# A graph layer's kernel: two engines' waits for their own last instruction become drains of the engine

## The chip, the cores and the metric

The kernel runs on one core of a Trainium2 chip. The metric is the time of one execution on the device in microseconds (us); lower is better. TensorE, VectorE, ScalarE, GpSimd (POOL) and SyncE (SP) each work through an instruction stream of their own and meet at semaphores, which are counters.

## What is computed

A relational graph layer with 6250 nodes of 128 features, 106250 edges sorted by target node, and 40 edge types. For each node and each type the features of the source nodes are summed, each sum is multiplied by its type's matrix, and the result is scaled, passed through one more matrix, and normalised:

```python
seg = edge_dst * r + edge_type
S = jax.ops.segment_sum(h[edge_src], seg, num_segments=n * r).reshape(n, r, d)
cnt = jax.ops.segment_sum(jnp.ones(edge_src.shape, h.dtype), seg, num_segments=n * r).reshape(n, r)
agg = jnp.einsum('nrd,rdf->nf', S, relation_weights) + cnt @ rFeatures
h = agg * norm                      # norm = deg ** -0.5
h = jax.nn.relu(h + h @ loop_weight)
x = _layernorm(x + h)
```

## The kernel before

The edges are cut into 831 tiles of 128; 17 tiles stand for one block, and there are 49 blocks of 128 target nodes. In the names below i is the block, k the tile in the block (0 to 16) and t = 17 i + k. The loop `step` is written out for each engine alike, so the order of work on an engine is the order in its own `step`.

What happens to one tile, in order:

- POOL gathers the 128 source rows of the tile from DRAM into `rows` (L520). It waits for TensorE's counter `tile_done`, because 17 tiles share the buffers.
- VectorE writes the one-hot `hot` (L818) seven tiles ahead: for each edge, which of 12 target columns and 40 types it belongs to.
- TensorE takes tiles in pairs. It waits until both one-hots are there and until the PSUM banks are free, which is told by `added` (L289, a helper that waits for a counter). Six banks serve in turn, so a tile waits for the addition some six tiles before it. Then it runs one small matmul for each tile (L1048) and two large ones for each tile (L1056) into the bank, and raises `tile_done` by 2 after the second tile of a pair.
- ScalarE copies 11 of the 12 columns of all 41 groups from the bank into `ring` in SBUF (L616), at a start column that it takes from a register. It raises `copied`.
- VectorE adds the first column to what stands in `ring` (L950), and raises `added`.

Between these, TensorE multiplies finished blocks of `ring` by the type matrices (L1068), VectorE merges and clears parts of `ring` (L886, L897, L912), makes further one-hots (L831, L838) and runs the norm of an older block in small steps spread over k (`finish`: L852 at k = 6, L857 at k = 7, L861 at k = 8, each issued behind the addition and the one-hot of that k), and ScalarE makes small copies (L631, L635, L658) and roots.

Windows of neighbouring tiles lie over each other in `ring`. So ScalarE's copy t waits for ScalarE's own copy t - 1 (`at_least(act, copied, t)`) beside the wait for TensorE, and VectorE's addition t waits for VectorE's own addition t - 1 (`at_least(dve, added, t)`) beside the waits for the copy and for the issued gathers. In the compiled program a wait rides on an instruction that follows it, or has an instruction of its own: ScalarE waits for its own copy in an instruction at L289 and for TensorE in the register operation at L616; VectorE waits for its own addition and the gathers in one instruction at L949, and for the copy in the register operation at L950.

Of the kernel before, what the change touches and what calls it, by code (L numbers as in the profile page):

```python
# [118 lines left out]
def build(nc, x, src_main, src_rest, dst_main, dst_rest, type_main, type_rest, r_features, relation_w, loop_w, out):  # L119
    with ExitStack() as ctx:  # L120
# [8 lines left out]
        def sem(name):  # L129
            return ctx.enter_context(nc.semaphore(name))  # L130
# [141 lines left out]
        copied = sem("copied")  # L272
        added = sem("added")
# [12 lines left out]
        def at_least(eng, s, v):  # L286

            if not isinstance(v, int) or v > 0:
                eng.wait_ge(s, v)  # L289

        def known(i, low):

            return not isinstance(i, int) or i >= low
# [18 lines left out]
        def tiles_of(i):  # L312

            return min(TPB, USED - i * TPB) if isinstance(i, int) else TPB
# [17 lines left out]
        def pair_ahead(i, k, by):  # L332

            j = k // 2 + by
            return (i, j) if j < GROUPS else (i + 1, j - GROUPS)
# [42 lines left out]
        def window(eng, regs, i, k):  # L378

            if k == 0:  # L380
                for reg in regs:
                    eng.free_register(reg)
                regs[:] = [eng.alloc_register(f"{eng.engine.name}_pos{i}_{n}") for n in range(TPB)]
                eng.load(regs, pos[0:1, i * POS:i * POS + TPB])  # L384
            return eng.snap(regs[k], donate=True, min_val=0, max_val=SEGS * SEG - WIN)
# [175 lines left out]
        def _(act):  # L561
# [22 lines left out]
            def high(i, j):  # L584

                at, whole = pair_rows(i, j)
                for k in range(at.start, at.stop):
                    act.wait_ge(gathered[k], (i + 1) * 16)
                nc.scalar.copy(rows[:, at, 0], whole).then_inc(high_done, 1)
# [6 lines left out]
            def step(i, tiles, sums, late, fin):  # L596
                if tiles and isinstance(i, int):
                    act.wait_ge(pos_ready, 16)
                for k in range(TPB):
                    if tiles and k < tiles_of(i):  # L600
                        t = i * TPB + k
                        if k % 2 == 0:
                            ahead, j = pair_ahead(i, k, HIGH_AHEAD)
                            if isinstance(ahead, int) and ahead < PLAIN_BLOCKS:
                                high(ahead, j)
                        if k == 0:
                            if isinstance(i, int) and i == 0:
                                act.wait_ge(ring_zero, len(CLEARS))
                            if known(i, 2):
                                act.wait_ge(cleared, i - 1)  # L610
                        if isinstance(i, int) and k in HIGH_AT.get(i, ()):
                            stage_high_part(stage_of(STAGE_BUFS, HIGH_AT, i, k))
                        start = window(act, regs, i, k)
                        act.wait_ge(tile_done, t + 1)
                        at_least(act, copied, t)
                        nc.scalar.copy(ring[:, :, bass.ds(start + 1, WIN - 1)],  # L616
                                       win_ps[bank_of(t)][:, :, 1:WIN]).then_inc(copied, 1)
                    if fin and tiles and k == FIN_TILE:
                        copy_fin(i - 3, fin_ps(i - 3))
                    if fin and tiles and not known_less(i, LAST) and k == FIN_LAST_TILE:  # L620
                        copy_fin(LAST - 2, fin_ps(LAST - 2))
                    if late and k == 8:
                        c = i - 2
                        if known(i, 3):
                            act.wait_ge(merged, i - 2)
                        at_least(act, fin_done, c)
                        if not tiles or not known(i, 3):
                            act.wait_ge(copied, min(i * TPB, USED))
                            act.wait_ge(added, min(i * TPB, USED))
                        s = seg_start(act, c)  # L630
                        nc.scalar.copy(cnt_sb[:], ring[:, R, bass.ds(s, BLOCK)] if not isinstance(s, int) else  # L631
                                       ring[:, R, s:s + BLOCK]).then_inc(agg_ready, 1)
                    if late and k == (SUMS_LATE - 1 if known_less(i, LAST) else LAST_LATE):
                        act.wait_ge(sums_done, i - 1)
                        nc.scalar.copy(agg_sb[:], sums_of(i - 2)).then_inc(agg_ready, 1)  # L635
                    if fin:
                        c = i - 3
                        if k == 5:
                            act.wait_ge(ln, c * LN_STEPS + 1)
                            nc.scalar.sqrt(deg_root[:], deg[:]).then_inc(rooted, 1)  # L640
                        if k == 10 and known_less(i, BLOCKS + 2):
                            act.wait_ge(ln, c * LN_STEPS + 4)
                            nxt = x[(c + 1) * P:min((c + 2) * P, N), :] if isinstance(c, int) else x[
                                bass.ds((c + 1) * P, P), :]
                            act.dma_start(x_blk[0:nxt.shape[0], :], nxt).then_inc(x_blk_loaded, 16)
                        if k == 12:
                            act.wait_ge(ln, c * LN_STEPS + 7)
                            nc.scalar.sqrt(var_root[:], var_eps[:]).then_inc(rooted, 1)
                        if k == 16:
                            act.wait_ge(ln, (c + 1) * LN_STEPS)  # L650
                            to = out[c * P:min((c + 1) * P, N), :] if isinstance(c, int) else out[bass.ds(c * P, P), :]
                            act.dma_start(to, out_sb[0:to.shape[0], :]).then_inc(stored, 16)  # L652
# [76 lines left out]
        def _(dve):  # L729
# [184 lines left out]
            def step(i, tiles, sums, late, fin):  # L914
                c = i - 3
                for k in range(TPB):
                    if sums and known(i, 2) and k == SAFE:
                        merge(i, tiles)
                    if tiles and k < tiles_of(i):
                        t = i * TPB + k  # L920
                        if k % 2 == 0:
                            ahead, j = pair_ahead(i, k, LOW_AHEAD)
                            if isinstance(ahead, int) and ahead < PLAIN_BLOCKS:
                                low(ahead, j)
                        if k == 3:
                            one_hot_nodes(i, 1)
                        if k == 4:
                            one_hot_types(i, 1)
                        if k == 11 and known_less(i, LAST):
                            one_hot_nodes(i + 1, 0)  # L930
                        if k == 12 and known_less(i, LAST):
                            one_hot_types(i + 1, 0)
                        if k in (6, 7) and isinstance(i, int) and i == 1:
                            clear_first(k)
                        if k == 13 and known(i, 1) and known_less(i, LAST):
                            clear_head(i)
                        if k == 14 and known(i, 1) and known_less(i, LAST):
                            clear_tail(i)
                        if isinstance(i, int) and k in LOW_AT.get(i, ()):
                            stage_low_part(stage_of(STAGED_BEFORE, LOW_AT, i, k))  # L940
                        start = window(dve, regs, i, k)

                        dve.wait_ge(copied, t + 1)
                        at_least(dve, added, t)
                        if k == 0 and known(i, 2):
                            dve.wait_ge(cleared, i - 1)
                        a = ring[:, :, bass.ds(start, 1)]
                        last = min(t + max(BEHIND, LEAD - t // LEAD_STEP), USED - 1)
                        dve.wait_ge(gather_issued, gathers_through(last))  # L949
                        nc.vector.tensor_tensor(a, a, win_ps[bank_of(t)][:, :, 0:1], ALU.add).then_inc(added, 1)  # L950
                        if known_less(t + AHEAD, USED):
                            one_hot(t + AHEAD, (t + AHEAD) % HOTS)
                    if fin:
                        finish(c, k)
# [257 lines left out]
```

## Time and profile before

| | |
|---|---|
| median of 3 runs | 1335.29 us (1333.6 to 1340.13) |
| profiled execution | 1333.25 us, its span 1331.4 us |
| TensorE matmul busy | 1052.3 us, 79% of the span |
| VectorE busy | 714.0 us, 54% |
| ScalarE busy | 519.7 us, 39% |
| POOL busy | 821.7 us, 62% |
| mean granted TensorE clock | 0.915 |

Busy time counts what an engine's own units do; waits, register operations and drains are the sequencer's and are not counted (a q behind an engine's name marks them). A matmul's end is modelled. In the list of waits an idle stretch is put down to what ended it; "remote" and "issue" stand where the profile shows no releaser on this core.

### The profile page before, as it was taken

To read this page: it belongs to the slowest core of one execution; us is meant where nothing else is said; L and a number is where in the kernel's file an instruction comes from. 1 tells how busy PE (TensorE), PEld (TensorE's weight loads), DVE (VectorE), ACT (ScalarE), POOL (GpSimd) and SP (SyncE) were. 2 spreads that over 40 slices of the span, in tenths; PEclk is the share of its full clock that TensorE was granted. 3 is DMA by queue.
4 is the path that set the end of the run, shared out by engine and by line. 5 is a ranking of instruction groups with operands and counts; after the bars stand their busy time and mean duration, and the time that the engine had idled before them with its cause. 6 is when DMAs were issued, how large, how long until landed. Compare 5 with 4: busy or idle time off the path is not lost. (4 is left out here: it accounts for less than half of the span.)

```text
span 1331.4 us, 23328 instructions
## 1 busy us (share of the span) xinstructions
PE 1052.3 (79%) x6713; PEld 922.5 (69%) x6713; DVE 714.0 (54%) x2570; ACT 519.7 (39%) x1119; POOL 821.7 (62%) x846
## 2 busy tenths in 40 slices
PE   2288778887887787888888877888888888788888
PEld 1167677766776676777777766877776777767777
DVE  6285555555555554555555554555555554555554
ACT  3164333433343333343333433433443343344332
POOL 7626666666666666666666666666666666666650
PEclk9988998989889989899898889888999898989889
DMA  7523333333333333333333333333333333333320
GB/s 242 176 99 87 98 92 89 88 91 92 88 93 89 94 88 93 92 90 91 98 90 91 91 91 93 88 97 92 90 89 92 95 89 92 96 90 94 88 83 15
DMA packets 66240, 127.04 MB, mean 95 GB/s; under 512 B 15828, under 2 KB 38446, under 8 KB 66110
## 3 DMA queue, kind: packets, MB, share of 16 engines
q0 software_dynamic: 39056, 105.51, 27.6%
q1 hardware_dynamic: 13022, 13.65, 3.2%
q10 hardware_dynamic: 14032, 6.35, 1.7%
q8 instruction: 56, 0.92, 0.3%
q14 instruction: 74, 0.61, 0.1%
HBM read 115.85 MB, written 9.60 MB: 94 GB/s over the span
## 5 line engine op out<-in xcount | busy, mean ns | idle before, releaser
L520 POOL DMA_INDIRECT rows<-x_parts,src x780 | 769.0, 986 | 448.7 <-issue 202.4
L616 ACT COPY ring<-win_ps 128x451 f32 x831 | 465.8, 561 | 728.2 <-remote 328.8
L1068 PEld LDWEIGHTS agg_ps<-ring,w 128*128 128x128 f32 x3936 | 609.6, 206 | 151.1 <-issue 100.0
L1068 PE MATMUL agg_ps<-ring,w 128*128 128x128 f32 x3936 | 633.8, 291 | 82.4 <-issue 79.0
L1056 PE MATMUL win_ps<-hot,rows 128*128 128x480 f32 x1662 | 613.3, 454 | 37.4 <-issue 33.2
L950 DVE TENSOR_TENSOR ring<-ring,win_ps 128x41 f32 x831 | 186.7, 225 | 589.9 <-ACT ring L616 464.4
L818 DVE TENSOR_SCALAR hot<-iota,key_f 128x480 fp32r<-128x480 f16 x831 | 391.9, 472 | 4.0 <-issue 3.3
L1056 PEld LDWEIGHTS win_ps<-hot,rows 128*128 128x128 f32 x1662 | 278.8, 207 | 54.2 <-issue 47.8
L1048 PEld LDWEIGHTS win_ps<-hot_node,hot_type 128*128 128x128 bf16 x831 | 76.0, 103 | 158.2 <-issue 109.6
L1048 PE MATMUL win_ps<-hot_node,hot_type 128*128 128x12 bf16 x831 | 88.6, 172 | 122.1 <-DVE ring L950 52.5
L527 POOL DMA_INDIRECT raw<-x,src x51 | 50.9, 998 | 21.4 <-issue 14.3
L838 DVE TENSOR_TENSOR hot_type<-iota,typ_f 128x320 bf16<-128x320 f16 x98 | 49.7, 508 | 0.0
L1094 PE MATMUL win_ps<-loop,agg_sb 128*128 128x128 f32 x96 | 26.1, 356 | 7.8 <-issue 7.8
L886 DVE TENSOR_TENSOR ring<-ring 128x492 f32<-128x492 f32 x48 | 31.9, 665 | 0.0
L897 DVE COPY ring<-zeros 128x492 f32<-128x492 f32 x47 | 30.9, 658 | 0.0
L912 DVE COPY ring<-zeros 128x492 f32<-128x492 f32 x47 | 30.4, 648 | 0.0
L1093 PEld LDWEIGHTS win_ps<-ones,cnt_sb 128*128 128x128 f32 x96 | 20.6, 215 | 12.9 <-issue 9.9
L831 DVE TENSOR_TENSOR hot_node<-iota,rel_f 128x96 bf16<-128x96 f16 x98 | 25.3, 258 | 0.4 <-issue 0.4
L658 ACT COPY fin_sb<-win_ps 128x129 f32<-128x129 f32 x48 | 13.0, 271 | 28.5 <-remote 26.4
L1094 PEld LDWEIGHTS win_ps<-loop,agg_sb 128*128 128x128 f32 x96 | 18.0, 225 | 8.5 <-issue 8.5
L1093 PE MATMUL win_ps<-ones,cnt_sb 128*128 128x1 f32 x96 | 15.3, 219 | 8.1 <-issue 8.0
L867 DVE TENSOR_SCALAR y_mid<-y_sb,y_sum 128x128 f32<-128x128 f32 x49 | 15.4, 315 | 0.1
(89 smaller groups left out, 227.5 us busy)
## 6 DMA issues: line engine op xcount, KB each, us to landing
rows<-x_parts,src POOLq DMA_INDIRECT x780
x_parts<-x_out SPq DMA_DIRECT2D x6, 512.0 KB
x_parts<-ring SPq DMA_DIRECT2D x6, 512.0 KB
out<-out_sb ACTq DMA_DIRECT2D x48, 64.0 KB
x_blk<-x ACTq DMA_DIRECT2D x47, 64.0 KB
w<-relation_w SPq DMA_DIRECT2D x8, 320.0 KB
x_in<-x SPq DMA_DIRECT2D x6, 256.0 KB
ring<-x SPq DMA_DIRECT2D x6, 256.0 KB
```

Of the source, the lines that this page charges most:

```text
L520: pool.indirect_dma_start(rows[0:n, k].rearrange("p c d -> p (c d)").bitcast(F32), None, x_parts, bass.IndirectOffsetOnAxis(ap=src[0:n, t: ...
L527: pool.indirect_dma_start(raw[:, t % RAW], None, x, bass.IndirectOffsetOnAxis(ap=src[:, t:t + 1], axis=0), engine_sem=gather_issued).then_ ...
L616: nc.scalar.copy(ring[:, :, bass.ds(start + 1, WIN - 1)], win_ps[bank_of(t)][:, :, 1:WIN]).then_inc(copied, 1)
L818: nc.vector.tensor_scalar(hot[:, buffer], iota[:], key_f[:, column(t)], None, ALU.is_equal).then_inc(hot_ready, 1)
L838: nc.vector.tensor_tensor(hot_type[:, at, 0:R], iota[:, 0:R].unsqueeze(1).to_broadcast([P, n, R]), typ_f[:, ts].unsqueeze(2).to_broadcast( ...
L886: nc.vector.tensor_tensor(ring[:, :, bass.ds(head, WIN)], ring[:, :, bass.ds(head, WIN)], ring[:, :, bass.ds(tail + BLOCK, WIN)], ALU.add) ...
L950: nc.vector.tensor_tensor(a, a, win_ps[bank_of(t)][:, :, 0:1], ALU.add).then_inc(added, 1)
L1048: nc.tensor.matmul(banks[bank_of(n)][:, R * WIN:COLS * WIN], hot_type[:, n % TPB], hot_node[:, n % TPB], start=True, stop=True)
L1056: ins = nc.tensor.matmul(banks[bank_of(t)][:, 0:R * WIN], of[:, part], hot[:, t % HOTS], start=False, stop=(part == PARTS - 1), skip_group ...
L1068: ins = nc.tensor.matmul(sums_of(c), w[:, r, :], ring[:, r, bass.ds(seg, BLOCK)], start=(r == 0), stop=(r == COLS - 1))
L1093: nc.tensor.matmul(ps[:, D:D + 1], cnt_sb[:], ones[:, 0:1], start=True, stop=True)
L1094: nc.tensor.matmul(ps[:, 0:D], agg_sb[:], loop[:], start=True, stop=True).then_inc(fin_done, 1)
```

## The change

Ahead of ScalarE's copy and VectorE's addition, the wait for the engine's own last instruction is taken out, and a drain of the engine is put in, in front of the wait for the other engine. All other waits, and the order of everything else, stay.

```diff
                         start = window(act, regs, i, k)
+                        act.drain()
                         act.wait_ge(tile_done, t + 1)
-                        at_least(act, copied, t)
                         nc.scalar.copy(ring[:, :, bass.ds(start + 1, WIN - 1)],
                                        win_ps[bank_of(t)][:, :, 1:WIN]).then_inc(copied, 1)
...
                         start = window(dve, regs, i, k)
 
+                        dve.drain()
                         dve.wait_ge(copied, t + 1)
-                        at_least(dve, added, t)
                         if k == 0 and known(i, 2):
                             dve.wait_ge(cleared, i - 1)
```

## Rows read from the trace of the kernel before

**Rows 1.** Busy time, share and instructions of each engine; span and mean granted clock.

```profile
PE 1052.3 (79%) x6713; PEld 922.5 (69%) x6713; DVE 714.0 (54%) x2570; ACT 519.7 (39%) x1119; POOL 821.7 (62%) x846
...
core 0: 1331.4 us, clock 0.915
```

**Rows 2.** Waits of the whole span: who waited for whom, us in total, times, longest.

```profile
DVE ring L950 <- ACT ring L616: 464.4, 192, 5.9
ACT ring L616 <- remote: 328.8, 84, 14.7
ACT ring L616 <- PE win_ps L1056: 236.7, 112, 6.5
...
ACT ring L616 <- ACT ring L616: 64.4, 359, 0.9
...
PE win_ps L1048 <- DVE ring L950: 52.5, 44, 3.5
```

**Rows 3.** Sequencer instructions by line: count, duration ns min/median/max, first and last start.

```profile
L289 ACTq EVENT_SEMAPHORE  x928: 17/17/17, 29.6 to 1315.1; - x186
...
L949 DVEq EVENT_SEMAPHORE  x831: 21/160/11289, 28.3 to 1309.7; - x167
...
L950 DVEq FUSED_REGOPS  x831: 46/46/46, 29.6 to 1310.3; - x167
```

**Rows 4.** VectorE's two drains, at the kernel's start and end, same columns.

```profile
L1197 DVEq DRAIN  x1: 10/10/10, 0.1 to 0.1; - x1
...
L120 DVEq DRAIN  x1: 40/40/40, 1331.0 to 1331.0; - x1
```

**Rows 5.** ScalarE by time, 733-740 us: start, us, instruction, idle time before and releaser.

```profile
733.46 0.58 ACT L616 COPY ring<-win_ps 128x451 f32 x1 [4.53 <-PE win_ps L1056]
734.21 0.54 ACT L616 COPY ring<-win_ps 128x451 f32 x1 [0.17 <-ACT ring L616]
...
735.55 0.27 ACT L635 COPY agg_sb<-agg_ps 128x128 f32<-128x128 f32 x1
735.71 0.55 ACT L616 COPY ring<-win_ps 128x451 f32 x1
```

**Rows 6.** VectorE by time in the same stretch.

```profile
734.17 0.22 DVE L950 TENSOR_TENSOR ring<-ring,win_ps 128x41 f32 x1 [4.39 <-ACT ring L616]
734.31 0.46 DVE L818 TENSOR_SCALAR hot<-iota,key_f 128x480 fp32r<-128x480 f16 x1
734.68 0.16 DVE L852 RECIPROCAL norm<-deg_root 128x1 f32<-128x1 f32 x1
734.88 0.23 DVE L950 TENSOR_TENSOR ring<-ring,win_ps 128x41 f32 x1
735.02 0.46 DVE L818 TENSOR_SCALAR hot<-iota,key_f 128x480 fp32r<-128x480 f16 x1
735.39 0.28 DVE L857 TENSOR_SCALAR h_sb<-fin_sb,norm 128x128 f32<-128x128 f32 x1
735.59 0.24 DVE L950 TENSOR_TENSOR ring<-ring,win_ps 128x41 f32 x1
735.73 0.47 DVE L818 TENSOR_SCALAR hot<-iota,key_f 128x480 fp32r<-128x480 f16 x1
736.11 0.30 DVE L861 TENSOR_TENSOR y_sb<-h_sb,x_blk 128x128 f32<-128x128 f32 x1
736.39 0.23 DVE L950 TENSOR_TENSOR ring<-ring,win_ps 128x41 f32 x1
```

**Rows 7.** TensorE's matmuls by time, 727-740 us.

```profile
728.27 0.68 PE L1056 MATMUL win_ps<-hot,rows 128*128 128x480 f32 x2
...
735.25 0.19 PE L1048 MATMUL win_ps<-hot_node,hot_type 128*128 128x12 bf16 x2 [1.19 <-DVE ring L950]
...
737.36 0.20 PE L1048 MATMUL win_ps<-hot_node,hot_type 128*128 128x12 bf16 x2
...
739.48 0.17 PE L1048 MATMUL win_ps<-hot_node,hot_type 128*128 128x12 bf16 x1
```

## The prediction

> **What bounds the kernel now.** Read the busy shares first [rows 1]. TensorE is busy for 79% of the span, VectorE for 54% and ScalarE for 39%, so no engine is full; TensorE comes nearest, at a mean granted clock of 0.915 [rows 1]. Next comes the list of waits [rows 2]. VectorE's longest wait is the window addition (L950) for ScalarE's copy (L616), 464.4 us in 192 stretches. ScalarE's longest are that copy's waits for TensorE's tiles, 328.8 us that the view puts down to no known engine ("remote") and 236.7 us to L1056, in 84 and 112 stretches. TensorE in turn waits for VectorE's addition, 52.5 us in 44 stretches. So the three engines stand in a ring: tile products, copy, addition, bank free, next tile products. Idle time of ScalarE and VectorE is idle time of the whole ring, and a step that gets longer on VectorE is free only while TensorE has other matmuls queued.
>
> The stretch from 733 to 740 us shows one turn of the ring [rows 5 to 7]. ScalarE's copy at 733.46 ends a wait of 4.53 us. VectorE's addition at 734.17 follows a wait of 4.39 us. Then copies and additions run one behind the other. TensorE, which had stopped for 1.19 us, starts its next pair of tiles at 735.25, 0.14 us after the end of the second addition of this run (734.88 + 0.23 = 735.11). Which tile is which follows from the code: L852, L857 and L861 are issued behind the additions k = 6, 7 and 8 of a block, and the single L1048 at 739.48 is k = 16, so the pair at 735.25 is k = 12 and 13, which needs the banks of k = 6 and 7, and the pair at 737.36 is k = 14 and 15, which needs those of k = 8 and 9.
>
> **ScalarE's side of the change.** The wait for its own counter is an instruction of its own today: 17 ns, then the register operation of 46 ns that also waits for the tile, then the copy [rows 3]. The end of one copy and the start of the next are 0.17 us apart when the tile is there already [rows 5], and all such gaps together are 64.4 us in 359 [rows 2]. The drain takes the place of that 17 ns instruction one for one. Drains on idle engines lasted 10 and 40 ns on VectorE [rows 4]; none in the trace of before stands behind a working engine. I take the gap as unchanged at 0.17 us, since in both forms the sequencer must learn that the copy has ended. It could shrink by half, 0.085 us, or grow by 0.085 us. A second effect is a loss: behind a small copy such as L635 the ring copy now starts before the small one has ended (735.55 + 0.27 = 735.82 against 735.71), and behind a drain it can't. That costs 0.11 + 0.17 = 0.28 us at this place. I cost it at nothing, because the copy that is moved (it would end at 736.54 in place of 736.26) feeds the addition k = 9, which by the next part comes at 737.11 anyway; without that cover it would be 0.28 us a block.
>
> **VectorE's side.** Today the sequencer waits for the previous addition in the instruction that also waits for the issued gathers (L949) [rows 3]. That wait ends when the previous addition ends, while the one-hot (L818) issued behind it is still running. So when the copy is there, the next addition is issued behind the running work and starts before that has ended: L950 at 735.59 beside L857, which ends at 735.39 + 0.28 = 735.67, an overlap of 0.08 us [rows 6]. The drain stands in front of all these waits. Behind it the sequencer reads neither the copy's counter nor the gathers' before the one-hot and whatever else was queued behind it have ended; then come a wait (21 ns at least), the register operation (46 ns) and the addition [rows 3]. Queued behind the drain are that addition and the next one-hot; TensorE's next pair waits for the one, ScalarE for neither. POOL's gathers wait for TensorE's tiles and not for VectorE, so no queue is passed.
>
> The price I call G: from the end of VectorE's last operation to the start of the addition. No row shows it. The nearest is ScalarE's 0.17 us [rows 5], which holds the same steps less one instruction; with a drain of 0.01 to 0.04 us on top [rows 4] I take G = 0.22 us. Lower end: the bare instructions, 10 + 21 + 46 ns = 0.08 us. Upper end: ScalarE's gap paid twice, 0.34 us. It can't lie below nothing if the drain waits for the engine; that it doesn't is a rival.
>
> The Trainium skill, "VectorE: DVE Perf Modes", section "The DRAIN you can't avoid", says that after every VectorE operation the next does not start until the pipe is empty, and that a semaphore on each operation costs nothing extra. By that alone a drain would take nothing away that VectorE still has. That would give rival 1; the overlap of 0.08 us in [rows 6] speaks against it here. The skill's "PSUM — Partial Sum Buffer", section "Engine vs sequencer instructions", says that "drain waits for the engine to go fully idle"; no row here shows that.
>
> Now the run of additions by hand [rows 6]. k = 6: VectorE had been idle for 4.39 us, the drain is long done, 734.17 stays. k = 7: the reciprocal ends at 734.68 + 0.16 = 734.84, plus G is 735.06, against 734.88: 0.18 later. k = 8: the one-hot starts 0.14 behind the addition and ends at 735.66, L857 starts 0.09 before that end and takes 0.28, so 735.85 + 0.22 = 736.07 against 735.59: 0.48 later. k = 9: by the same steps 736.68 for the one-hot, 736.89 for L861, and the addition at 737.11 against 736.39: 0.72 later. So 0.2 to 0.3 us are lost at every addition that doesn't follow an idle VectorE.
>
> What of it reaches TensorE [rows 7]: the pair k = 12, 13 starts 0.14 us behind the addition k = 7, without any spare time, so it comes 0.18 us later. The pair k = 14, 15 needs the addition k = 9, which ends at 736.62, and starts at 737.36: of those 0.74 us 0.14 is the least, 0.60 is spare. 0.72 - 0.60 = 0.12, less than the 0.18 that TensorE is late already. So this run costs 0.18 us.
>
> **The sum.** ScalarE waits for TensorE in 84 + 112 = 196 stretches [rows 2], which is the number of runs, 831 / 196 = 4.2 tiles each. 196 x 0.18 = 35 us. The profiled execution took 1333.25 us (span 1331.4 and 1.85 around it) and would take 1368; the median of the three runs is 1335.29, 2 us more. I predict 1370 us.
>
> With G = 0.08 the addition k = 7 comes only 0.04 us later, 196 x 0.04 = 8 us: 1343. For the other end see the second rival.
>
> **Rivals.** (1) Nothing to measure: the drain waits for less than I think, or TensorE's queue hides the delay. For it: TensorE stops for the addition in only 44 stretches [rows 2]; 44 x 0.04 = 2 us, 1337. Against it: the overlap above. Chance 0.14.
>
> (2) The whole lateness is carried on. TensorE's records at 728.27 (0.68 us long) end at 728.95, yet ScalarE sees that tile only at 733.46, 4.53 us of waiting [rows 5, 7]. If what holds it up is counted from the point where TensorE's sequencer passes its last wait for an addition, then the spare 0.60 us isn't spare, and each run hands on the lateness of its last addition. A run of 4.2 tiles ends at about k = 9 of the sample: 0.72 us, and in half of the runs 98 x 0.72 = 71 us: 1406. With G = 0.34 the same additions come 0.30, 0.72 and 1.08 later, 98 x 1.08 = 106 us: 1441. Chance of over 1400: 0.20.
>
> (3) Faster: ScalarE's pairs of copies close up. If the drain sees the copy's end sooner than the counter does, the gap of 0.17 us goes to 0.085, 359 times, 31 us on ScalarE. It decides from the point where VectorE's G is so small (0.08 or less) that ScalarE sets the pace, as today; then half of it, where TensorE waits without spare time, gives 16 us: 1319. For it: in today's run the additions follow the copies, not VectorE's own work, for k = 6 and 7. Against it: the same drain would have to be quick on one engine while the other loses its overlap. Chance 0.11.
>
> **How the numbers follow.** A measurement of this kernel can tell about 0.5%, 7 us. My forecast (some 1343 to 1400) has 0.55, rival 2 has 0.20, rival 1 has 0.14, rival 3 has 0.11. Slower by over 0.5%: 0.55 + 0.20 = 0.75; within: 0.14; faster: 0.11. The range goes from 1328, which takes in rival 1 and half of what lies below it, to 1430, short of rival 2's far end; about 2 in 10 lie outside.
>
> **What would show it.** Right: drain records of VectorE that last as long as the one-hot beside them, no L950 that starts before the end of the operation in front of it, a distance of about 0.22 us there, a smaller wait of L950 for L616 than 464.4 us, and more than 52.5 us of TensorE waiting for L950. The second copy of a pair still 0.17 us behind the first. Wrong: additions that still overlap (rival 1), a gap of ScalarE's copies well under 0.17 us with VectorE's additions still right behind them (rival 3), or TensorE late by more than its waits for L950 tell (rival 2).

## The result and the profile after

The changed kernel takes 1342.78 us in the median (1340.34 to 1346.6, 14 runs) against 1335.29 us before (1333.31 to 1340.13, 14 runs). The ratio is 1.0052, with a 95% interval of 1.0038 to 1.0065. The change costs 7.5 us; forecast were 35. The profiled execution took 1344.68 us, 11.4 us more than that of the kernel before.

Busy shares and span after, the lines that answer to [rows 1]:

```profile
PE 1059.2 (79%) x6713; PEld 925.0 (69%) x6713; DVE 772.0 (57%) x2570; ACT 527.6 (39%) x1119; POOL 831.3 (62%) x846
...
core 0: 1342.9 us, clock 0.919
```

The list of waits after, against [rows 2]:

```profile
DVE ring L950 <- ACT ring L616: 347.5, 249, 5.2
ACT ring L616 <- remote: 337.2, 81, 14.1
...
ACT ring L616 <- PE win_ps L1056: 190.2, 112, 4.8
ACT ring L616 <- issue: 179.4, 631, 11.4
...
PE win_ps L1048 <- DVE ring L950: 86.9, 86, 7.0
...
PE agg_ps L1068 <- issue: 40.8, 66, 1.2
```

Two lines matter. TensorE waits 86.9 us for the addition in 86 stretches, against 52.5 in 44: 34.4 us more. That this is so near the 35 us of the forecast's sum is luck: the sum took 0.18 us for each of 196 runs of tiles, and the rows show 42 stretches more. But TensorE's idle time ahead of L1068, for which the profile shows no releaser, was longer before. This is the group of that line in TensorE's lines of the kernel before (busy, mean ns, idle time in front, and what ended it):

```profile
L1068 PE MATMUL agg_ps<-ring,w 128*128 128x128 f32 x3936 | 633.8, 291 | 82.4 <-issue 79.0 <-DVE ring L950 0.9 <-DVE ring L886 0.2
```

79.0 us have become 40.8, 38.2 us less. What the one wait took, this idle time gave back: all of TensorE's idle time, span less busy time, is 279.1 us before and 283.7 after, only 4.6 us more.

The changed instructions themselves, by line (count, duration in ns as minimum/median/maximum, first and last start), against [rows 3]:

```profile
L614 ACTq DRAIN  x831: 8/561/1471, 25.3 to 1320.4; - x167
...
L943 DVEq DRAIN  x831: 19/771/9367, 25.4 to 1321.1; - x167
...
L949 DVEq EVENT_SEMAPHORE  x831: 21/21/50, 34.9 to 1321.5; - x167
```

VectorE's drain lasts 771 ns in the middle, longer than a one-hot, and the wait behind it (L949), 160 ns before, is down to its bare 21: the waiting has moved into the drain. VectorE by time in the changed kernel, against [rows 6]:

```profile
704.67 0.23 DVE L950 TENSOR_TENSOR ring<-ring,win_ps 128x41 f32 x1 [0.26 <-issue]
704.81 0.46 DVE L818 TENSOR_SCALAR hot<-iota,key_f 128x480 fp32r<-128x480 f16 x1
706.37 0.23 DVE L950 TENSOR_TENSOR ring<-ring,win_ps 128x41 f32 x1 [1.10 <-DMA rows<-x_parts,src]
706.51 0.46 DVE L818 TENSOR_SCALAR hot<-iota,key_f 128x480 fp32r<-128x480 f16 x1
707.22 0.23 DVE L950 TENSOR_TENSOR ring<-ring,win_ps 128x41 f32 x1 [0.26 <-issue]
```

No addition of this stretch starts beside the operation in front of it, and none in the whole trace; before, 452 of the 831 did. The one at 707.22 comes 0.26 us behind the end of the one-hot: this is the G of the prediction, taken there as 0.22. ScalarE by time, against [rows 5]:

```profile
700.35 0.58 ACT L616 COPY ring<-win_ps 128x451 f32 x1 [0.16 <-issue]
701.09 0.59 ACT L616 COPY ring<-win_ps 128x451 f32 x1 [0.16 <-issue]
```

The gap between copies is 0.16 us, 0.17 before.

### The profile page after: what moved, and what is told of

The parts are those of the page before. It is cut to its first block, busy times and chain, and to the rows that moved or that the text cites. A ratio compares the mean times of both kernels' runs of the same rounds, so it can differ in the third digit from the quotient of the medians.

```text
span 1342.9 us, 24113 instructions
## 1 busy us (share of the span) xinstructions
PE 1059.2 (79%) x6713; PEld 925.0 (69%) x6713; DVE 772.0 (57%) x2570; ACT 527.6 (39%) x1119; POOL 831.3 (62%) x846
## 4 chain that ended last, share of the span: by engine, by line
PE 43%; issue 18%; another core or an unknown queue 11%; ACT 9%; DVE 7%; ACTq 5%; DVEq 4%; POOL 4%; DMA 1%; SPq 0%; POOLq 0%
PE win_ps L1056 20%; PE agg_ps L1068 19%; ACT ring L616 8%; POOL rows L520 3%; DVEq L943 3%; DVE ring L950 2%; ACTq L614 2%; ACTq L384 2%; PE win_ps L1048 2%; DVE hot L818 1%; DMA rows<-x_parts,src 1%; PE win_ps L1094 1%; ACTq L616 1%; PE win_ps L1141 1%
## 5 line engine op out<-in xcount | busy, mean ns | idle before, releaser
L520 POOL DMA_INDIRECT rows<-x_parts,src x780 | 778.7, 998 | 449.8 <-issue 207.6
L616 ACT COPY ring<-win_ps 128x451 f32 x831 | 464.8, 559 | 708.7 <-remote 337.2
L1068 PEld LDWEIGHTS agg_ps<-ring,w 128*128 128x128 f32 x3936 | 608.2, 207 | 104.6 <-issue 54.3
L1068 PE MATMUL agg_ps<-ring,w 128*128 128x128 f32 x3936 | 626.3, 292 | 43.6 <-issue 40.8
L1056 PE MATMUL win_ps<-hot,rows 128*128 128x480 f32 x1662 | 615.5, 455 | 39.4 <-issue 37.5
L950 DVE TENSOR_TENSOR ring<-ring,win_ps 128x41 f32 x831 | 189.0, 227 | 548.0 <-ACT ring L616 347.5
L818 DVE TENSOR_SCALAR hot<-iota,key_f 128x480 fp32r<-128x480 f16 x831 | 412.8, 497 | 1.7 <-issue 1.7
L1056 PEld LDWEIGHTS win_ps<-hot,rows 128*128 128x128 f32 x1662 | 280.9, 209 | 50.5 <-issue 46.0
L1048 PEld LDWEIGHTS win_ps<-hot_node,hot_type 128*128 128x128 bf16 x831 | 69.6, 102 | 202.5 <-issue 143.8
L1048 PE MATMUL win_ps<-hot_node,hot_type 128*128 128x12 bf16 x831 | 88.3, 172 | 151.7 <-DVE ring L950 86.9
L648 ACT ACTIVATE var_root<-var_eps 128x1 f32<-128x1 f32 x46 | 9.3, 203 | 41.8 <-DVE var_eps L870 22.0
L640 ACT ACTIVATE deg_root<-deg 128x1 f32<-128x1 f32 x46 | 9.3, 203 | 27.1 <-issue 14.5
```

The source lines that it names most:

```text
L520: pool.indirect_dma_start(rows[0:n, k].rearrange("p c d -> p (c d)").bitcast(F32), None, x_parts, bass.IndirectOffsetOnAxis(ap=src[0:n, t: ...
L616: nc.scalar.copy(ring[:, :, bass.ds(start + 1, WIN - 1)], win_ps[bank_of(t)][:, :, 1:WIN]).then_inc(copied, 1)
L818: nc.vector.tensor_scalar(hot[:, buffer], iota[:], key_f[:, column(t)], None, ALU.is_equal).then_inc(hot_ready, 1)
L1048: nc.tensor.matmul(banks[bank_of(n)][:, R * WIN:COLS * WIN], hot_type[:, n % TPB], hot_node[:, n % TPB], start=True, stop=True)
L1056: ins = nc.tensor.matmul(banks[bank_of(t)][:, 0:R * WIN], of[:, part], hot[:, t % HOTS], start=False, stop=(part == PARTS - 1), skip_group ...
L1068: ins = nc.tensor.matmul(sums_of(c), w[:, r, :], ring[:, r, bass.ds(seg, BLOCK)], start=(r == 0), stop=(r == COLS - 1))
```

## The experiments

The theories at the outset. A: the additions get later as forecast, and pauses of TensorE take the lateness back. B: ScalarE wins back what VectorE loses. The four runs of this first part share their runs of the kernel before, 1335.79 us. Each later set has runs of its own of the kernel before, from 1334.68 to 1353.93 us, so sets are compared by their ratios.

**ScalarE's drain alone, VectorE's drain alone.** Each is the changed kernel with the other engine's edit undone.

```diff
+                        act.drain()
                         act.wait_ge(tile_done, t + 1)
-                        at_least(act, copied, t)
```

> Only ScalarE's wait becomes a drain. Theory A (VectorE's additions do get later, and most of that is hidden by pauses of TensorE's instruction issue that are there anyway): ScalarE's pair gap falls from 0.17 to 0.16 us and the small-copy overlap goes, both hidden: 1333 to 1339 us, within 0.3% of before. Theory B (ScalarE's part wins back what VectorE's part loses): 1307 to 1318 us, some 20 to 28 us faster than before.

```diff
+                        dve.drain()
                         dve.wait_ge(copied, t + 1)
-                        at_least(dve, added, t)
```

> Only VectorE's wait becomes a drain. Theory A: 1339 to 1347 us, the whole of the change's +7.5 us, with TensorE's waits for the addition L950 near 87 us as after the change (52.5 before) and less idle time put down to issue ahead of L1068. Theory B: 1360 to 1372 us, some 25 to 37 us slower than before.

Measured: ScalarE's drain 1335.23 us, ratio 0.9999 (0.9978 to 1.002); VectorE's 1341.98 us, 1.0053 (1.0036 to 1.0071). TensorE's waits with ScalarE's drain alone:

```profile
PE agg_ps L1068 <- issue: 77.5, 124, 1.2
...
PE win_ps L1048 <- DVE ring L950: 52.2, 48, 2.9
```

and with VectorE's alone:

```profile
PE win_ps L1048 <- DVE ring L950: 76.0, 83, 3.2
PE agg_ps L1068 <- issue: 57.9, 103, 1.5
```

The whole cost is VectorE's. ScalarE's drain gains and loses nothing that can be measured, so B falls. The first pair of lines stands within 2 us of the kernel before, so the shift in the second is larger than the scatter seen there. Its size is not fixed: 23.5 us more waiting for the addition here, 34.4 in the changed kernel, with the same drains of VectorE and the same time within the noise.

**Two drains more.** The changed kernel with three drains ahead of each addition.

```diff
-                        dve.drain()
+                        for _ in range(3):
+                            dve.drain()
```

> The change with two more drains in front of each addition, which on an idle VectorE cost about 0.07 us each, so 0.14 us more at each addition behind running work. Theory A with cover left over: 3 to 6 us on top of the change, 1345 to 1350 us. Theory A with the cover used up: the extra lateness goes through in full, 196 runs of 0.14 us or more, 1370 us or over. Theory B: in proportion to its 35 us for 0.33 us, so 15 us more, 1355 to 1362 us.

Measured: 1348.42 us, 1.011 (1.0087 to 1.0134), 5.6 us over the changed kernel; TensorE waits 105.8 us for the addition, 19 more. So a part is taken back of this dose too. The additions start 0.34 us behind the operation in front, 0.26 with one drain, so a further drain costs 0.04 us and not the expected 0.07.

**VectorE's drain behind the addition** rather than in front of the waits, so that the next one-hot is what it holds up.

```diff
-                        at_least(dve, added, t)
...
                         nc.vector.tensor_tensor(a, a, win_ps[bank_of(t)][:, :, 0:1], ALU.add).then_inc(added, 1)
+                        dve.drain()
```

> ScalarE's drain as in the change; VectorE's drain stands right behind each addition, ahead of the next one-hot, instead of ahead of the next addition's waits. The next addition can again be issued while the one-hot runs (overlap of 0.08 us back), and the one-hot starts some 0.3 us behind the addition's start instead of 0.14. Theory A: the loss on VectorE is about 0.17 us a tile, half of the change's: 1335 to 1341 us, between before and after. Theory B: 1320 to 1330 us, since ScalarE's gain stays and VectorE's loss is halved.

Measured: 1340.03 us, 1.004 (1.0023 to 1.0056). Its interval overlaps that of VectorE's drain in front, so whether the place matters is not settled.

**Instructions added to TensorE.** Two no-operations were written ahead of each tile's large matmuls, in the kernel before and in the changed one (before beside them: 1353.93 us).

```diff
+                for _ in range(2):
+                    pe.nop(nofuse=True)
                 of = rows[:, k]
```

> The kernel before with two empty instructions (no-ops) of TensorE's sequencer ahead of each tile's large matmuls: 1662 on top of some 14000 instructions of TensorE, 12% more, and no more work. Theory A1 (the pauses of TensorE's issue come after a fixed number of its instructions, and they share in setting the time): 12% more pauses, 1350 to 1420 us. Theory A2 (the pauses have another cause, such as time or data): the no-ops are passed while queued matmuls run, 1333 to 1342 us.

> The changed kernel with the same no-ops on TensorE. Theory A1: more pauses give more cover, so the drains cost no more than their 7.5 us on top of the kernel before with no-ops, 0 to 7 us. Theory A2: the same 7.5 us on top of it. If the pauses cover nothing: the no-ops and the drains add up or hinder each other, over 10 us on top of it.

Measured: 1357.98 us, 1.0028 (1.0014 to 1.0042), and 1363.31 us, 1.0063 (1.0041 to 1.0086). The trace of the first shows no no-operation, but this at their line:

```profile
L1055 PEldq EVENT_SEMAPHORE  x807: 51/51/51, 23.2 to 1333.6; - x162
```

These are the waits for the tiles' gathered rows, which ride on the weight loads in the kernel before and now stand by themselves: 807 instructions, 41 us of TensorE's sequencer, and 4 us came of it. It is half of the 1662 instructions that were meant, so the version of theory A in which the pauses come after a fixed number of TensorE's instructions was hardly tested. A later run with twelve no-operations was to be a larger dose:

```diff
+                for _ in range(12):
+                    pe.nop(nofuse=True)
                 of = rows[:, k]
```

> The kernel before with twelve no-operations in place of two ahead of each tile's large matmuls. Two gave 807 more instructions of 51 ns on TensorE's sequencer, 41 us, and cost 0.28%, 4 us; twelve give about 807 + 10 x 831 = 9100 instructions, 465 us. Theory A, told for any delay of TensorE (its issue idle time of 79 + 33 + 30 us ahead of its matmuls takes a delay back until it is used up): the time rises by 465 less 142 us, 320 us, or less where the no-operations run ahead of matmuls still at work, and the issue idle time ahead of L1068 goes to near nothing. Rival (TensorE's sequencer has time to spare all along): 6 times 4 us, 24 us more.

It holds the same 807 instructions at that line, so it is no dose at all: 1337.38 us, 1.0024 (1.0002 to 1.0046), a repetition of the run with two.

**Less work for TensorE.** One large matmul in place of two for each tile.

```diff
-                for part in range(PARTS):
+                for part in range(1):
...
-                                           start=False, stop=(part == PARTS - 1), skip_group_check=True)
+                                           start=False, stop=True, skip_group_check=True)
```

> The kernel before without each tile's second large matmul (the low parts of the features are left out of the sums): 831 matmuls of 0.45 us and as many weight loads fewer, 1662 instructions of TensorE fewer. TensorE then has less work queued between two waits. All theories: faster, 1080 to 1250 us, by what POOL's gathers (780 of 0.99 us and 0.3 us between them, 1003 us) and the ring of copies and additions allow.

> The changed kernel without each tile's second large matmul. Theory A (the change's delay is hidden by TensorE's queue and pauses): with less queued work and fewer pauses the additions are exposed, and the drains cost more than 7.5 us on top of the kernel before without it, 15 to 60 us. Rival (the delay was small in itself, VectorE has time to spare): 0 to 8 us, as with the full work.

Measured: 1338.42 us, 0.9884 (0.9865 to 0.9904), and 1345.38 us, 0.9933 (0.9916 to 0.9949). Theory A as it then stood expected 15 to 60 us between the two; 7.0 were found. Half of the large matmuls is worth 1.2%; TensorE's busy time fell from 1052.3 to 964.9 us only, as each matmul took longer: 0.55 us for a large one, 0.454 before, at a mean granted clock of 0.828 against 0.915 (1 is the level of 2.4 GHz).

**Eight drains more.** Nine ahead of each addition (before beside this run and the next two: 1352.68 us).

```diff
-                        dve.drain()
+                        for _ in range(9):
+                            dve.drain()
```

> The changed kernel with nine drains in place of one ahead of each addition of VectorE. Two more drains cost 1348.42 against 1342.78 us, 5.6 us, and TensorE's waits for the addition rose from 86.9 to 105.8 us, 19 us. Theory A (the additions' lateness reaches TensorE in full and shorter pauses of TensorE, the issue idle time of 40.8 us ahead of L1068 in the changed kernel, take most of it back): eight more drains make the waits 4 x 19 = 76 us longer, the pauses give back at most 41, so the time is 1343 + 35 to 76, some 1378 to 1420 us, with that idle time near nothing. Rival C (VectorE has time to spare and few additions are waited for, a straight line): 4 x 5.6 = 22 us more, 1365 us, with the idle time of L1068 as it was. If VectorE's own work set the time from some dose on, 831 x 8 x 0.07 = 465 us would be the most that could come on top.

Measured: 1524.85 us, 1.1263 (1.1228 to 1.1298). Both numbers expected were far too low. TensorE's matmul groups of this kernel (one line is added to the file, so L1057 stands for L1056, L1069 for L1068, L1049 for L1048, L951 for L950):

```profile
L1057 PE MATMUL win_ps<-hot,rows 128*128 128x480 f32 x1662 | 629.7, 466 | 2.1 <-issue 1.2 <-remote 1.0
L1069 PE MATMUL agg_ps<-ring,w 128*128 128x128 f32 x3936 | 629.4, 297 | 6.0 <-DVE ring L886 1.8 <-issue 0.3
...
L1049 PE MATMUL win_ps<-hot_node,hot_type 128*128 128x12 bf16 x831 | 86.6, 171 | 418.2 <-DVE ring L951 296.2 <-issue 78.7 <-DVE hot_type L838 37.6
```

The idle time without a releaser ahead of L1069 is used up, 0.3 us, and the wait for the addition is 296.2 us. There is a reserve, and this dose is beyond it.

**More work on VectorE, in another place.** A second one-hot for each tile, into a buffer that nobody reads, before and after the change.

```diff
+        spare = sb("spare", [P, 2, R * WIN], BF16)
...
+                if t >= 8 if isinstance(t, int) else True:
+                    nc.vector.tensor_scalar(spare[:, buffer % 2], iota[:], key_f[:, column(t)], None, ALU.is_equal)
                 nc.vector.tensor_scalar(hot[:, buffer], iota[:], key_f[:, column(t)], None, ALU.is_equal).then_inc(
```

> The kernel before, with a second one-hot in front of each one-hot, written to a buffer that nobody reads (some 0.3 to 0.47 us more for VectorE in each tile, 250 to 390 us in all, so VectorE's busy time goes from 714 to some 960 to 1100 us). Rival C (VectorE has time to spare): the wait of the addition for the copy shrinks by about as much and the time stays within 1340 to 1360 us. Theory A: the additions come later by the second one-hot wherever they follow each other, TensorE waits for them well over 100 us (52.5 today) and the time is 1380 to 1500 us.

> The changed kernel with the same second one-hot. What it takes over the kernel before with a second one-hot is the price of the drain where VectorE has less time to spare. Theory that VectorE's spare time between the runs of tiles is what hides the drain's loss of 0.2 to 0.3 us for each addition: that price rises from 7.5 us to 50 us or more, at most 831 x 0.25 = 208 us. Rival (the price hangs on TensorE or on a fixed number of places): 5 to 15 us again.

Measured: 1355.31 us, 1.0022 (1.0006 to 1.0038), and 1366.18 us, 1.0099 (1.007 to 1.0127). The added group of the first:

```profile
L820 DVE TENSOR_SCALAR spare<-iota,key_f 128x480 bf16<-128x480 f16 x823 | 283.0, 344 | 0.4 <-issue 0.4
```

283 us of added operations, which raise VectorE's busy time from 714.0 to 905.1 us, cost 2.6 us of time. The drains on top cost 10.9 us, not the 50 expected of a VectorE that runs out of spare time. But TensorE's granted clock was not the same in the two. Busy time, span and TensorE's wait for the addition without the change (three lines are added ahead of them in the file, so L1051 stands for L1048 and L953 for L950):

```profile
PE 1064.5 (79%) x6713; PEld 926.6 (69%) x6713; DVE 905.1 (67%) x3393; ACT 521.8 (39%) x1119; POOL 897.7 (66%) x846
...
core 0: 1352.2 us, clock 0.904
...
PE win_ps L1051 <- DVE ring L953: 58.7, 70, 2.9
```

and with it:

```profile
PE 1011.5 (74%) x6713; PEld 857.3 (63%) x6713; DVE 982.7 (72%) x3393; ACT 527.3 (39%) x1119; POOL 836.8 (61%) x846
...
core 0: 1362.6 us, clock 0.983
...
PE win_ps L1051 <- DVE ring L953: 146.6, 149, 7.1
```

TensorE waits 87.9 us more for the addition, and at the higher clock it is busy for 53 us less with the same 6713 matmuls. So here faster matmuls give time back beside the drains, and the pair does not settle what VectorE's spare time hides.

**What sets the pace.** Copies of 5 columns in place of 11 from the seventh block on, and sums over every second relation only, the latter before and after the change (before beside them: 1335.9 us).

```diff
+                        cols = WIN - 1 if isinstance(i, int) and i < 6 else 5
-                        nc.scalar.copy(ring[:, :, bass.ds(start + 1, WIN - 1)],
-                                       win_ps[bank_of(t)][:, :, 1:WIN]).then_inc(copied, 1)
+                        nc.scalar.copy(ring[:, :, bass.ds(start + 1, cols)],
+                                       win_ps[bank_of(t)][:, :, 1:cols + 1]).then_inc(copied, 1)
```

> The kernel before with ScalarE's copy cut from 11 to 5 columns from the seventh block on; the other columns are left out of the sums. By the 0.56 us of a copy of 451 columns and the 0.27 us of one of 128 a copy of 205 takes about 0.34 us, 0.22 us less, 729 times. Theory that the ring of tile, copy, addition and next tile sets the pace: two copies stand ahead of the second addition of each of the 196 runs, 2 x 0.22 x 196 = 86 us less, or more where further copies count, so 1.06 x less than before (a ratio of 0.94 or below). Rival (copies and additions have time to spare, as the second one-hot of VectorE that cost 2.6 us suggests): within 1% of before.

```diff
-                for r in rs:
+                for r in [r for r in rs if r % 2 == 0]:
```

> The kernel before with TensorE's sums over the relations (L1068) made for every second relation only; the others are left out. That takes 3936 / 2 x 0.161 = 317 us of TensorE's busy time. Theory that TensorE's work with the pauses ahead of L1068 sets the pace: the time falls by 100 us or more (ratio 0.92 or below), and the issue idle time ahead of L1068 (79 us) by half. Rival (the time hangs on something that no engine's amount of work changes, as with the large matmuls, where a quarter of the work was worth 1.2%): ratio 0.97 to 1.

> The changed kernel with the same sums left out. Its time over that of the kernel before with half the sums is the drains' price where TensorE has half of the work between its tiles. Theory A (the pauses ahead of L1068 take the additions' lateness back): half of the pauses are gone, so the price rises from 7.5 us to the 35 us that the waits grow by. Rival: 5 to 11 us as in all pairs so far.

Measured: short copies 1329.68 us, 0.9963 (0.9941 to 0.9986); half the sums 1309.51 us, 0.9805 (0.9778 to 0.9832), and with the change 1320.35 us, 0.9889 (0.9855 to 0.9924). The ring's length doesn't set the pace: ScalarE's busy time fell from 519.7 to 375.3 us and the time by 0.4%. And the drains cost 10.8 us although the pauses ahead of L1068 were nearly gone. TensorE's waits with half the sums:

```profile
PE win_ps L1048 <- DVE ring L950: 251.3, 106, 7.3
...
PE win_ps L1048 <- issue: 99.0, 46, 11.9
...
PE agg_ps L1068 <- issue: 17.6, 19, 1.8
```

and with the change on top:

```profile
PE win_ps L1048 <- DVE ring L950: 319.9, 165, 5.3
...
PE win_ps L1048 <- issue: 39.0, 43, 7.7
...
PE agg_ps L1068 <- issue: 3.3, 4, 1.0
```

69 us more waiting for the addition, 74 us less idle time without a releaser, now mostly at L1048. So theory A had the place wrong: it isn't the pauses of one line that take the lateness back, and idle time of TensorE at one line doesn't measure it.

**A drain of TensorE.** The theory left, D: TensorE really works some us behind its records, on a queue of issued matmuls, and a pair that is issued 0.2 us later only joins that queue later. One drain of TensorE in each block was to measure the queue, and to empty it (before beside these two: 1334.68 us).

```diff
+                if k == 8:
+                    pe.drain()
                 of = rows[:, k]
```

> The kernel before with one drain of TensorE in each block (49 in all), between the small matmuls of the tile k = 8 and its large ones. In the trace ScalarE sees a tile up to 8 us after the recorded end of its matmuls (4.53 us of waiting in the sample). Theory D (TensorE really works some us behind its matmul records; this backlog is what takes an addition's lateness back, since the next pair only joins a queue): the drains last 2 to 6 us in the middle and ScalarE's copies that wait start right behind the end of one. Rival (the records are about right and only the counter is seen late): a drain lasts no longer than the last matmuls, under 1 us, and copies still wait for several us behind it. The time: 49 drains that empty the queue cost some 0.2 to 0.5 us each, 10 to 25 us, by theory D (TensorE goes on working while the drain waits); 49 x 3 us, 150 us, if what it waits for would else have been hidden.

> The changed kernel with the same drains of TensorE. Theory D: the backlog behind one place in 17 tiles is gone, so the drains of VectorE cost a little more than 7.5 us there: 8 to 15 us over the kernel before with TensorE's drains, and TensorE's drains are shorter than in that kernel, as its pairs come later. Rival: the same 7.5 us, with equal drains of TensorE.

The drain's line in the kernel before with these drains:

```profile
L1055 PEldq DRAIN  x49: 248/3047/8022, 63.2 to 1330.5; - x49
```

The shortest, 0.25 us, bounds what a drain costs by itself. The drain's instruction also carries the wait for the tile's gathered rows; by the trace's semaphore events these had landed over 15 us before its end in 46 of the 49 blocks, so the gathers don't explain its length. TensorE, ScalarE's copies and one operation of VectorE by time in the same kernel, around the drain that the trace has at 606.3, 3052 ns long (two lines are added to the file, so L1070 stands for L1068 and L1058 for L1056):

```profile
605.72 0.68 PE L1058 MATMUL win_ps<-hot,rows 128*128 128x480 f32 x2
...
606.23 0.83 PE L1070 MATMUL agg_ps<-ring,w 128*128 128x128 f32 x6
...
606.89 0.20 PE L1048 MATMUL win_ps<-hot_node,hot_type 128*128 128x12 bf16 x2
...
607.06 0.58 ACT L616 COPY ring<-win_ps 128x451 f32 x1
...
607.81 0.58 ACT L616 COPY ring<-win_ps 128x451 f32 x1 [0.17 <-issue]
...
609.03 0.30 DVE L857 TENSOR_SCALAR h_sb<-fin_sb,norm 128x128 f32<-128x128 f32 x1
...
609.38 0.69 PE L1058 MATMUL win_ps<-hot,rows 128*128 128x480 f32 x2 [2.28 <-issue]
```

By the records TensorE has ended at 607.09. The drain goes on to some 609.3, and the next large matmul follows at 609.38, 2.3 us behind the end of the last record. Over all blocks the drain lasts 3.05 us in the middle and up to 8.02, as D expected; in 17 of the 49 it ends within 0.04 us of the last record, in 27 more than 1 us behind it.

But a queue of unfinished tiles is not what the sample shows. L857 is issued behind the addition k = 7, so the copies at 607.06 and 607.81 are those of k = 6 and 7, and their last large matmuls are the two at 605.72, which end at 606.40 by the records. They were done, and ScalarE had been told, before 607.06. By the semaphore events TensorE's counter was raised at 606.41, 0.01 us behind the recorded end. Only six matmuls of L1070 and two small ones stand behind it, some 0.8 us by the records, and the drain goes on for 2.9 us after it.

The kernel before speaks the same way about the sample of the prediction. The records of the three pairs k = 6 to 11 end at 728.95, 731.31 and 732.76; the counter is raised for them at 733.35, 733.55 and 733.66. Work that fills 3.8 us of the records can hardly have been done within 0.31 us, so what came late here is TensorE's report at least as much as its work. In that whole trace 137 of the 399 raises that it holds come within 0.06 us of a recorded end, the others later, and 104 of the 398 intervals between raises are under 0.3 us, though the recorded ends of two pairs are 1.2 us or more apart in all cases but one. So TensorE often keeps to its records, and at other times it reports several pairs at once. What holds the reports back, and the drain with them, is open.

The times: 1355.1 us, 1.014 (1.0094 to 1.0186), and with the change 1381.53 us, 1.0342 (1.0294 to 1.0389). So with TensorE drained once in 17 tiles, the drains of the change cost 26.4 us, 3.5 times the 7.5. The same 49 drains also cost 20 us by themselves. TensorE's recorded waits for the addition don't tell of this: 50.5 and 81.1 us, 31 apart, hardly other than 34 without the drains of TensorE. The expected 8 to 15 us were too few, and of the shorter drains that were expected only the median came true, not the longest. The drain's line with the change:

```profile
L1055 PEldq DRAIN  x49: 245/2213/9828, 58.5 to 1350.3; - x49
```

This shows that the price depends on something that a drain of TensorE takes away. That this is a queue of unfinished matmuls is not shown, and the two paragraphs on the reports speak against it.

A rival that no run tests is the granted clock. It is higher with the change in every pair. The mean over the runs goes from 0.902 in the kernel before (the 27 runs beside the first four experiments) to 0.922 in the changed kernel (16 runs), from 0.904 to 0.920 with the added waits, from 0.834 to 0.855 with one large matmul, from 0.897 to 0.974 with two one-hots and from 0.828 to 0.857 with half the sums. With TensorE's drains it rises least, from 0.909 to 0.920, and there the price is highest. So a faster TensorE may give back part of what the waits take; the profiles of the main pair, at 0.915 and 0.919, do not show it (busy 1052.3 and 1059.2 us). Why so little follows from taking work out is open too: where TensorE lost work and stood idle for longer, its mean granted clock was lower (0.832 with half the sums), but no run parts the two.

## Why the prediction was off

**The step that failed** is "What of it reaches TensorE", and with it the term of the sum, 196 x 0.18 = 35 us. It took each of the 196 runs of tiles to make TensorE late by 0.18 us, and that lateness to be time. The runs showed this in its place: the waits for the addition grow by 34.4 us, but TensorE's idle time in all by 4.6 us, and 7.5 us came through, some 0.04 us for each of the 196 runs. "Without any spare time" was read off one pair of tiles. The same rows had TensorE stop for the addition in only 44 stretches [rows 2]; the prediction gave that number to rival 1, and the sum went by the 196 of ScalarE. By 44 x 0.18 it would have been 8 us, which is near the measured 7.5 but no proof, as the stretches became 86.

What takes the rest back is shown only in part. It has a limit (nine drains), it is smaller where TensorE is drained once in a block (26.4 us), and in one pair TensorE, at a higher granted clock, is busy for 53 us less. Which of these holds for the change itself stays open.

The sample held a sign that a later start need not be a later result. ScalarE saw a tile at 733.46 whose records end at 728.95 [rows 5, 7]. The prediction used that for rival 2, in which all lateness is handed on. It can as well speak for the opposite: what is reported 4.5 us late for another reason need not come later for a start 0.18 us later. That is argued and not shown. The Trainium skill, "Perfetto Trace Analysis", section "Tensor Engine Instruction (MATMUL, LD_WEIGHTS)", says that the profiler estimates the end of a TensorE instruction from its size and does not observe the array; in the trace of before 137 of 399 raises of the counter agree with the estimated end within 0.06 us, and those of the others that can be matched come up to some 8 us behind it. The Trainium skill, "TensorE: Matmul & The Clock Gate", section "Architectural detail: the array is 16× 32×32, not 1× 128×128", gives TensorE's queue a depth of 64 instructions; no run here counts them.

The other steps:

- VectorE's overlap is lost, and G is 0.26 us at 707.22 where 0.22 was taken: right in kind, 0.04 us short. The sentence of the Trainium skill, "VectorE: DVE Perf Modes", section "The DRAIN you can't avoid", by which the next operation does not start until the pipe is empty, would give no change if taken alone; VectorE's drain alone gives 1.0053 (1.0036 to 1.0071), so the measurement decides against it here.
- ScalarE's drain is free (0.9999), as costed, and its gap closes by 0.01 us of the 0.085 that rival 3 wanted. Rival 3 is out.
- Rival 1 named TensorE's queue as what hides the delay, and gave 1337 us. Four fifths of the forecast's 35 us were hidden, though by a queue is not shown; its other half, a drain that waits for less, did not happen. The measured 1342.78 us lies nearest to the forecast's own lower end, 1343, and that is luck, as that end came from a small G, and G was larger than forecast.
- Rival 2 is out: nothing is handed on in full until the dose is several times larger (nine drains).
- The wait of L950 for L616 fell, 464.4 to 347.5 us, and TensorE's for L950 rose, as listed under what would show it. Both came true, and neither measures the cost.

No version tried that keeps all of the computation beats the kernel before.

## What to carry to other kernels

In this kernel a drain in place of a wait on a counter cost nothing on ScalarE, where little is queued behind the awaited copy (0.9999), and took VectorE's overlap with the one-hot queued behind the addition (0.26 us from its end to the next addition). Before a delay is multiplied into a cost, count the stretches in which the engine behind it really stops (44 here, not 196), and compare that engine's idle time in all, its busy time and its granted clock, and not one of its waits alone. Where another engine sees TensorE's result microseconds behind the recorded end, don't take the recorded waits as lost time. And ask how large the cover is: two drains more cost 5.6 us, eight more cost 12.6% of the time in all.

## What the runs showed of the hardware that was not expected

- A drain of TensorE lasted 3.05 us in the median and up to 8.02 us in the kernel before, where the recorded work ahead of the sample's drain had 0.8 us left.
- TensorE's counter comes in bursts: in the kernel before 104 of 398 intervals between raises are under 0.3 us, though the recorded ends of two pairs of tiles are 1.2 us or more apart in all cases but one.
- With VectorE's drains TensorE's mean granted clock was higher, from 0.902 to 0.922 for the change and from 0.897 to 0.974 with the second one-hot.
- TensorE's idle time without a releaser ("issue") traded nearly one for one with its waits for another engine: 38.2 us less ahead of L1068 against 34.4 us more ahead of L1048.
- Twelve no-operations in a row left the same 807 instructions at their line as two, and these are waits for gathered rows.
- 283 us of added operations on VectorE, 144 us less on ScalarE, and half of TensorE's large matmuls less each moved the time by only 0.2 to 1.2%.
